# Earlier start of the first chunk, separate chains for values and key transposes, and another FFN pace in a one-core attention and FP4-FFN kernel

### What is the reference?

```python
def reference(x, ...):
    xn = layernorm(x)
    a = xn + global_latent_attn(rmsnorm(xn, norm1_w), ...)   # 16 heads of 8, 4 KV heads,
                                                             # K and V through a latent of 32, causal
    a = a + local_gqa_attn(rmsnorm(a, norm2_w), ...)         # window of 32 tokens, causal
    q = fp4_quant_dequant                                    # blocks of 16 along the last dim
    h = silu(q(xn) @ q(w_gate).T) * (q(xn) @ q(w_up).T)      # inner width 352
    return x + a + q(h) @ q(w_down).T
# attention: q and k get RoPE, then an RMS norm per head; softmax(q k / sqrt(8)) v, then wo
```

### What does the change do?

The first chunk of x is loaded as two halves, one from SyncE's queue and one from ScalarE's, each with a semaphore. The latent weights (`kvd`, `kvup`) and the query weight with `norm1_w` get semaphores of their own; before, every use of an attention weight waited for all eleven loads. The copies of the values out of the projection become items of their own (`vals`), for the first global and the last local chunk in a chain of their own; the weight steps and all key transposes become chains too. Before the first score units exist, VectorE takes only steps of five named chains. The global and the local norm roots get their own scratch buffers (`of_norm`), with the waits that this needs. The planner's ranks, patience, FFN pace and assumed load times change.

```diff
-JOB_BANK, JOB_SLACK = 6, 1.77
+JOB_BANK, JOB_SLACK = 6, 1.69
...
-PATIENCE = {"start": 1.06, "middle": 0.11, "tail": 0.13}
...
+VALUES_ASIDE = (("global", 0), ("local", NC - 1))
+FIRST_CHAINS = ("keys", "key_roots", "turned_global", "weights", "local")
+PATIENCE = {"start": 0.18, "middle": 0, "tail": 0.07}
+RANK = {"weights": 0.73, "vals": 2.64, "turns": 1.16, "between": 0.11, "post": 2.41, "final": 0.1, "local": 2.87,
+        "local_last": 2.11, "keys_soon": 0.34, "keys": 2.17, "ffn_late": 2.76, "ffn": 2.29, "downs_held": 0.1,
+        "downs": 3, "qk": 1.28, "qk_early": 1.56, "pv": 2.71, "pv_single": 1.53, "pv_lag": 3}
...
-HELP_SLOW = 2.93
-SAME_MODE, SCORES_AHEAD, PV_HOLD = 0.92, 0, 6
+HELP_SLOW = 0.13
+SAME_MODE, SCORES_AHEAD, PV_HOLD = 0.83, 1.79, 0
...
-HELP_LATE, HELP_BUSY = -0.22, 1.23
+HELP_LATE, HELP_BUSY = -0.36, 1.98
...
-FFN_FROM, FFN_TO = 76.59, 118.77
-BLOCK_PACE, KEYS_LEAD = 1.43, 97.94
-X_LOADED = (4.8, 5.6, 6.3, 7.0)
-WEIGHTS_LOADED, FFN_LOADED = 7.0, 9.0
+FFN_FROM, FFN_TO = 143.93, 93.92
+BLOCK_PACE, KEYS_LEAD = 2.14, 76.71
+X_LOADED, HALF_LOADED = (3.1, 6.0, 6.8, 7.6), 3.4
+LATENT_LOADED, WEIGHTS_LOADED, FFN_LOADED = 4.7, {"w_q": 5.4, "w_local": 7.0}, 10.4
...
 def prep(k, c):
-    items = [("norm", k, c), ("turn_x", k, c)] + [("proj", k, c, i) for i in range(n_proj(c))]
-    if k == "local":
-        items.append(("projv", c))
-    return items + [("rope", k, c)] + [
-        x for gp in range(GROUP_PAIRS) for x in (("q_turn", k, c, gp), ("k_turn", k, c, gp))]
+    halves = range(n_proj(c))
+    items = [("norm", k, c), ("turn_x", k, c)]
+    if (k, c) in VALUES_ASIDE:
+        items += [("proj", k, c, i) for i in halves]
+    else:
+        items += [x for i in halves for x in (("proj", k, c, i), ("vals", k, c, i))]
+        if k == "local":
+            items.append(("projv", c))
+    return items + [("rope", k, c)] + [("q_turn", k, c, gp) for gp in range(GROUP_PAIRS)]
...
+    aside = {f"values_{k}": [("vals", k, c, i) for i in range(n_proj(c))] + [("projv", c)] * (k == "local")
+             for k, c in VALUES_ASIDE}
+    key_turns = {f"turned_{k}": [("k_turn", k, c, gp) for c in range(NC) for gp in range(GROUP_PAIRS)] for k in ("global", "local")}
...
-        waiting = self.next_block < RG * len(self.quads) and self.scores_left(t) < JOB_SLACK
+        waiting = self.rank is RANK and self.next_block < RG * len(self.quads) and self.scores_left(t) < JOB_SLACK
...
+        if self.rank is RANK_TAIL and self.help_step(t, 1e9, True):
+            return True
...
         for name in self.chains:
+            if not self.units and name not in FIRST_CHAINS:
+                continue
...
+        of_norm = {k: [sb(f"{n}_norm_{k}", [P, 2 * CT]) for n in ("na", "nt", "nu")] for k in KINDS}
...
-            sp.dma_start(x_sb[:, chunk(0), :], x_v[:, chunk(0), :]).then_inc(x_loaded[0], 16)
-            sp.dma_start(kvd_raw[:], g_kv_down).then_inc(attn_w_loaded, 16)
-            sp.dma_start(kvup[:, 0:KC], g_k_up).then_inc(attn_w_loaded, 16)
-            sp.dma_start(kvup[:, KC:2 * KC], g_v_up).then_inc(attn_w_loaded, 16)
-            sp.dma_start(wq_raw["global"][:], g_wq).then_inc(attn_w_loaded, 16)
...
+            sp.dma_start(x_sb[:, 0:SIZES[0] // 2, :], x_v[:, 0:SIZES[0] // 2, :]).then_inc(x_loaded[0], 16)
+            sp.dma_start(kvd_raw[:], g_kv_down).then_inc(latent_w_loaded, 16)
+            sp.dma_start(kvup[:, 0:KC], g_k_up).then_inc(latent_w_loaded, 16)
+            sp.dma_start(wq_raw["global"][:], g_wq).then_inc(query_w_loaded, 16)
...
         def _(act):
+            act.dma_start(x_sb[:, SIZES[0] // 2:SIZES[0], :], x_v[:, SIZES[0] // 2:SIZES[0], :]).then_inc(half_loaded, 16)
+            act.dma_start(kvup[:, KC:2 * KC], g_v_up).then_inc(latent_w_loaded, 16)
             act.dma_start(rope_sb[:], rope_tables).then_inc(rope_loaded, 16)
...
                 if kind == "w_turn":
-                    pe.wait_ge(attn_w_loaded, 16 * 11)
+                    pe.wait_ge(latent_w_loaded, 16 * 3)
...
                 if kind == "w_q":
-                    dve.wait_ge(attn_w_loaded, 16 * 11)
+                    dve.wait_ge(query_w_loaded, 16 * 2)
```

More of the change, by code:

```diff
@@ L55 @@
 MODE_SWITCH = {"qk": 0.107, "pv": 0.14, "full": 0.1}
-PATIENCE = {"start": 1.06, "middle": 0.11, "tail": 0.13}
[L57 to L62, removed]
-HELP_SLOW = 2.93
-SAME_MODE, SCORES_AHEAD, PV_HOLD = 0.92, 0, 6
+VALUES_ASIDE = (("global", 0), ("local", NC - 1))
[4 more added lines that the diff above has]
+        "downs": 3, "qk": 1.28, "qk_early": 1.56, "pv": 2.71, "pv_single": 1.53, "pv_lag": 3}
+RANK_TAIL = {"vals": 2.25, "turns": 1.43, "between": 0.46, "post": 1.62, "final": 2.64, "local": 1.99,
+             "local_last": 0.18, "ffn_late": 0.1, "ffn": 2.02, "downs_held": 1.61, "downs": 1.65, "qk": 2.7,
+             "qk_early": 2.07, "pv": 1.1, "pv_single": 0.1, "pv_lag": 1.94}
+HELP_SLOW = 0.13
+SAME_MODE, SCORES_AHEAD, PV_HOLD = 0.83, 1.79, 0
 PE_LATE = 0.23
-HELP_LATE, HELP_BUSY = -0.22, 1.23
+HELP_LATE, HELP_BUSY = -0.36, 1.98
 IDLE, IDLE_END, IDLE_EACH = 0.7, 0.3, 0.22
@@ L185, in prep @@
 def prep(k, c):
-    items = [("norm", k, c), ("turn_x", k, c)] + [("proj", k, c, i) for i in range(n_proj(c))]
-    if k == "local":
-        items.append(("projv", c))
-    return items + [("rope", k, c)] + [
-        x for gp in range(GROUP_PAIRS) for x in (("q_turn", k, c, gp), ("k_turn", k, c, gp))]
+    halves = range(n_proj(c))
[7 more added lines that the diff above has]
+    return items + [("rope", k, c)] + [("q_turn", k, c, gp) for gp in range(GROUP_PAIRS)]
 def make_chains():
     keys = [x for c in range(NC) for x in prep("global", c) + [("xn", c)]]
-    keys[1:1] = [("w_turn",), ("w_q",), ("w_up",)]
+    weights = [("w_turn",), ("w_q",), ("w_up",)]
     between = [x for c in range(NC) for x in (("wo_turn", "global", c), ("wo", "global", c))]
@@ L206, in make_chains @@
     roots = {k: [("root", k, c) for c in range(NC)] for k in ("global", "local")}
-    return {"key_roots": roots["global"], "value_roots": roots["local"], "turns": [], "between": between, "post": post, "local": local, "keys": keys, "ffn": ffn, "downs": downs, "final": final}
+    aside = {f"values_{k}": [("vals", k, c, i) for i in range(n_proj(c))] + [("projv", c)] * (k == "local")
+             for k, c in VALUES_ASIDE}
+    key_turns = {f"turned_{k}": [("k_turn", k, c, gp) for c in range(NC) for gp in range(GROUP_PAIRS)] for k in ("global", "local")}
+    return {**aside, **key_turns, "weights": weights, "key_roots": roots["global"], "value_roots": roots["local"], "turns": [], "between": between, "post": post, "local": local, "keys": keys, "ffn": ffn, "downs": downs, "final": final}
 RSQRT, QUANT_END = 9, 9
@@ L306, in steps @@
         n = min(2, SIZES[c] - 2 * half)
-        return [(one(n * (QC + KC)), (), act(n * (QC + KC)))] + [(0.19, (), act(32) + 0.09)] * n
+        return [(one(n * (QC + KC)), (), act(n * (QC + KC)))]
+    if kind == "vals":
+        return [(0.19, (), act(32) + 0.09)] * min(2, SIZES[item[2]] - 2 * item[3])
     if kind == "projv":
@@ L400, in pe_ready @@
         if kind == "w_turn":
-            return WEIGHTS_LOADED
+            return LATENT_LOADED
         if kind == "w_up":
@@ L411, in pe_ready @@
             c = item[1]
-            t = max(self.seen("DVE", ("proj", "local", c, i)) for i in range(n_proj(c)))
+            t = max(self.seen("DVE", ("vals", "local", c, i)) for i in range(n_proj(c)))
             if c >= LOCAL_BUFS and self.quads_done <= self.last_quad.get(("local", c - LOCAL_BUFS, GROUP_PAIRS - 1), 1e9):
@@ L441, in step_ready @@
         if kind == "norm" and item[1] == "global":
-            t = X_LOADED[min(item[2], len(X_LOADED) - 1)]
+            t = HALF_LOADED if item[2] == 0 and op == SIZES[0] // 2 else X_LOADED[min(item[2], len(X_LOADED) - 1)]
+            if op == 2 * SIZES[item[2]] + 1 and item[2]:
+                t = max(t, self.seen("DVE", ("root", "global", item[2] - 1)))
         elif kind == "norm":
             t = self.seen("DVE", ("wo", "global", item[2]))
+            if op == 1 and item[2]:
+                t = max(t, self.seen("DVE", ("root", "local", item[2] - 1)))
         elif kind == "xn":
@@ L448, in step_ready @@
             t = self.seen("DVE", ("proj",) + item[1:] + (n_proj(item[2]) - 1,))
+            if op == SQUARES and item[2]:
+                t = max([t] + [self.seen("PE", ("k_turn", item[1], item[2] - 1, gp)) for gp in range(GROUP_PAIRS)])
         elif kind == "gate":
@@ L465, in step_ready @@
         elif kind in ("w_q", "w_local"):
-            t = WEIGHTS_LOADED
+            t = WEIGHTS_LOADED[kind]
         elif kind == "quant_w":
@@ L475, in step_ready @@
                 t = max(t, self.seen("DVE", ("rope", item[1], item[2] - 1)))
-            if op:
-                t = max(t, self.seen("DVE", ("root",) + item[1:3]))
+        elif kind == "vals":
+            t = max(self.seen("DVE", ("proj",) + item[1:]), self.seen("DVE", ("root",) + item[1:3]))
         elif kind == "root":
```

(74 more changed lines are left out.)

4 lines of the change are left out of this document (2 added, 2 removed).

### What does the profiler show before the change?

One profiled execution on the slowest core, in us unless ns is written; L12 is line 12 of the kernel. 1 busy time (PEld: TensorE's weight loads), 2 busy tenths in 40 slices (PEclk: granted clock), 3 DMA queues, 4 the chain that ended last, 5 costly groups with the idle time before them and its releaser, 6 DMA issues.

```text
span 338.3 us, 10744 instructions
## 1 busy us (share of the span) xinstructions
PE 324.3 (96%) x4510; PEld 166.3 (49%) x4510; DVE 271.2 (80%) x735; ACT 296.6 (88%) x349; POOL 9.6 (3%) x34
## 2 busy tenths in 40 slices
PE   7999999999989999889999999999999999999995
PEld 2545454545534543445445545544445544478554
DVE  2998999999999986798976449725659977399994
ACT  1269989999999999999999999999999999984450
POOL 7300000000000000000000000000000000000000
PEclk9999999999999999999999999999999999999999
DMA  6200000000000000000000000000000000001021
GB/s 190 67 3 2 2 1 5 2 2 2 2 3 3 2 2 0 2 3 4 3 2 0 2 2 2 2 4 2 0 2 2 2 2 3 3 2 35 0 64 31
DMA packets 6676, 3.89 MB, mean 11 GB/s; under 512 B 1062, under 2 KB 6502, under 8 KB 6630
## 3 DMA queue, kind: packets, MB, share of 16 engines
q1 hardware_dynamic: 5766, 2.73, 2.9%
q10 hardware_dynamic: 864, 0.49, 0.5%
HBM read 2.17 MB, written 1.05 MB: 10 GB/s over the span
## 4 chain that ended last, share of the span: by engine, by line
PE 63%; DVE 25%; ACT 7%; issue 4%; POOL 0%; ACTq 0%; DVEq 0%; POOLq 0%
PE o_acc L1265 30%; PE scores L1225 9%; PE scores L1401 7%; ACT probs L1175 6%; PE scores L1291 5%; PE scores L1331 3%; DVE o_sb L1625 2%; PE scores L1420 2%; PE scores L1409 1%; PE scores L1361 1%; DVE QT_local L1688 1%; DVE qs L1467 1%; DVE q_tmp L1475 1%; PE scores L1375 1%; PE scores L1239 1%
## 5 line engine op out<-in xcount | busy, mean ns | idle before, releaser
L1175 ACT ACTIVATE probs<-scores 128x1024 f32<-128x1024 f32 (+1 forms) x295 | 271.0, 1055 | 4.8 <-PE scores L1230 2.5
L1265 PE MATMUL o_acc<-probs,Vg 128*32 128x256 f32 (+1 forms) x2304 | 144.0, 373 | 3.7 <-ACT probs L1175 2.3
L1265 PEld LDWEIGHTS o_acc<-probs,Vg 128*32 128x32 f32 x2304 | 60.9, 109 | 61.1 <-issue 22.2
L1225 PE MATMUL scores<-QT_global,KT_g 32*128 32x512 f16 (+3 forms) x640 | 53.7, 351 | 1.1 <-ACT probs L1175 0.5
L1225 PEld LDWEIGHTS scores<-QT_global,KT_g 32*128 32x128 f16 x640 | 14.3, 91 | 50.8 <-ACT probs L1175 40.0
L1291 PE MATMUL scores<-ident 128*128 128x512 f16 x128 | 32.4, 399 | 2.3 <-POOL ident L1069 1.9
L1760 DVE SCALAR_TENSOR_TENSOR h<-t_gate,scores 128x352 f32<-128x352 f32 x16 | 8.3, 517 | 27.6 <-ACT t_gate L1185 27.6
L1401 PE MATMUL scores<-wguT,xqT 128*128 128x352 f32 x64 | 26.8, 507 | 0.2
L1291 PEld LDWEIGHTS scores<-ident 128*128 128x128 f16 x128 | 12.3, 102 | 16.6 <-issue 3.9
L1765 DVE SCALAR_TENSOR_TENSOR h<-h,scores 128x352 f32<-128x352 f32 x16 | 8.3, 517 | 10.9 <-PE scores L1401 10.4
L1401 PEld LDWEIGHTS scores<-wguT,xqT 128*128 128x128 f32 x64 | 9.7, 188 | 7.3 <-issue 3.6
(11 more groups left out here) (195 smaller groups left out, 401.7 us busy)
## 6 DMA issues: line engine op xcount, KB each, us to landing
x_sb<-in_L_attn_hidden SPq DMA_DIRECT2D x4, 256.0 KB, 4.5
out<-x_sb SPq DMA_DIRECT2D x4, 256.0 KB, 2.3
rope_sb<-rope_tables ACTq DMA_DIRECT2D x1, 256.0 KB, 3.7
hq<-in_L_ffn_w_gate SPq DMA_DIRECT2D x1, 176.0 KB
hq<-in_L_ffn_w_up SPq DMA_DIRECT2D x1, 176.0 KB
wd_raw<-in_L_ffn_w_down SPq DMA_DIRECT2D x1, 176.0 KB, 4.8
l_wq_raw<-in_L_attn_l_wq ACTq DMA_DIRECT2D x1, 64.0 KB, 3.5
g_wq_raw<-in_L_attn_g_wq SPq DMA_DIRECT2D x1, 64.0 KB, 3.3
```

Source lines behind the costliest of these rows:

```text
L1175: nc.scalar.activation(probs[:, slot:slot + nb, 0:wide], scores[:, u["bank"]:u["bank"] + nb, 0:wide], ACT.Exp, scale=EXP_SCALE).then_inc(e ...
L1225: mm = nc.tensor.matmul(scores[:, banks[i], p.col:p.col + p.hi - p.lo], KT["global"][rows[i], p.g, 0, p.k0:p.k0 + P], qt[:, p.lo:p.hi], st ...
L1265: mm = nc.tensor.matmul(o_acc[RQ * i:RQ * (i + 1), lo:hi], v, probs[:, (RG * n + i) % RING, at:at + hi - lo], start=q.first and part == 0 ...
```

### What were the times without the change?

| what | value |
|---|---|
| time, median of 3 (lowest to highest) | 340.57 us (340.31 to 341.03) |
| profiled execution: time, span in the trace | 341.06 us, 338.3 us |
| TensorE (PE) busy | 324.3 us, 96% |
| ScalarE (ACT) busy | 296.6 us, 88%, of it exponentials (L1175) 271.0 us |
| VectorE (DVE) busy | 271.2 us, 80% |
| filler matmuls on the identity (L1291) | 128, 32.4 us of the PE time |
| chain that ended last, by engine | PE 63%, DVE 25%, ACT 7%, issue 4% |

### What happened to the run time?

New time over old: 0.9969, so close to no change.

The kernel after takes 339.62 us (median; 339.4 to 340.0), the kernel before 340.57 in the same comparison: ratio 0.9969, 95% interval 0.9956 to 0.9982. It is 0.3% faster; 335.6 was forecast, with a range that ended at 339.6. The profiled execution has a span of 337.5 us (338.3 before).

The account below looks back on a forecast made before the run. ScalarE was taken as the pace from 40 to 300 us and VectorE as the limit after. 340.6 - 3.3 (head) + 0.5 (middle) - 2.2 (tail) = 335.6 us, 8 times in 10 between 331.5 and 339.6.

Parts of the forecast that it names:

- The head: Start to first exponential: own semaphores, halved x load and moved value copies bring it from 24.07 to near 20.8, minus 3.3 us.
- The projection: In the head: its start moves from 10.72 to near 7.7 us, 3.0 us sooner.
- The head start arrives nearly whole: From 40 to 300 us ScalarE is the pace, so an earlier first exponential arrives nearly whole at that stretch's end.
- The middle: Scores and exponentials stay the same work; ScalarE may get more or fewer copies: plus 0.5 us.
- The tail: After 300 us: FFN blocks started with the scores leave fewer quantisations where VectorE limits; minus 2.2 us, least certain.
- The way to the slower side that was named: From 40 to 300 us: early FFN work delays exponentials by 2%, 5 us, tail unchanged: 342.3 us; slower given 0.12.

### Why was the prediction wrong?

The main cause: the earlier head is carried to the end microsecond for microsecond, as forecast, but the new instruction order behind it takes 1.5 us longer from the first exponential to the end. The two parts were measured apart, each with the other held (in brackets the first exponential of the profiled execution):

| | late head | early head |
|---|---|---|
| old order | 340.75 us (reference) [24.07] | 338.72 us, ratio 0.9942 (0.9926 to 0.9959) [22.16] |
| new order | 342.17 us, ratio 1.0048 (1.0022 to 1.0074) [24.66] | 339.62 us, ratio 0.9969 (0.9956 to 0.9982) [21.80] |

With the old order and only the loads, a shorter filler group and one FFN step moved, the kernel took 338.72 us, faster than the whole change. With the new order and only the head made late, it took 342.17, slower than before. The heads are not quite equal along a row or column, so the cleaner figure is the time from the first exponential to the end of the span: 314.2 us in the old order with either head, 315.7 in the new one with either.

*The head, forecast 24.07 to 20.8 us: right in kind, 1.0 us too large, its reason half right.* The forecast had the latent weights' transpose held until 8.29 us by eleven weight loads. The trace of the kernel before shows no such wait: the load issued last, at 3.63 us, took 3.4 us and so had landed at about 7.0, and the transpose came right behind 20 filler matmuls, a group that the planner sizes by an assumed landing (7.0 us before, 4.7 now) and an assumed 0.22 us each, where they took 0.33. TensorE's first filler group, kernel before and kernel after:

```profile
1.88 6.58 PE L1291 MATMUL scores<-ident 128*128 128x512 f16 x20 [1.88 <-POOL ident L1069]
```

```profile
1.88 3.65 PE L1340 MATMUL scores<-ident 128*128 128x512 f16 x10 [1.88 <-POOL ident L1113]
```

Both the semaphores and the shorter group changed here, and no run has one without the other. With the loads as they are issued now the old wait does bind: put back, it held the transpose until 9.33 us.

The projection was forecast at 7.7 us and starts at 7.51, partly by luck: x arrived 0.9 us sooner than allowed for (first statistics at 3.18 instead of 4.1) and was copied by 6.70, but the projection then waited, 0.39 us at the last, for VectorE to scale the latent weights. Behind it 0.94 us is lost. VectorE waits for the last of six attention weights to scale the local weights, in front of its copy of the projection, and that copy starts 0.65 us after the matmuls end (timeline of VectorE, kernel after):

```profile
9.03 0.34 DVE L1784 TENSOR_SCALAR l_wqkv<-l_wq_raw,n2w 128x128 f32<-128x128 f32 x1 [1.10 <-DMA l_wo_sb<-in_L_attn_l_wo]
...
9.73 0.48 DVE L1725 COPY raw_global<-scores 128x320 f32<-128x320 f32 x1
...
17.18 0.69 DVE L1670 COPY k_wide_global<-k_stack_global 128x2048 f16<-128x2048 f16 x1
...
19.32 0.68 DVE L1725 COPY KT_g<-scores 128x1024 f16<-128x1024 f16 x1
19.92 2.48 DVE L1747 STREAM_TRANSPOSE QT_global<-q_stack_global 128x512 f16<-128x512 f16 x4
```

The last three rows are the second part: VectorE now makes two key copies that ScalarE made before, in front of the query transposes. Those start 9.67 us after RoPE's first step (10.25), against 8.08 before (13.02 to 21.10); a shorter way from there to the first exponential (1.88 us instead of 2.97) gives part of it back.

*The head start arrives nearly whole: right.* With the order held and the head moved by 2.86 us, every later milestone moved by 2.84 to 2.86; with the old order it was 1.91 and 1.92. Each of the two orders kept its stage lengths to within 0.1 us when the start moved.

*The middle, forecast +0.5 us: the step that failed, +2.7 measured.* The prediction took the middle's length as ScalarE's work, unchanged but for a few copies. ScalarE's work did stay the same, and yet the middle got longer. From the second chunk's first exponential to the last dense ones (busy us of PE, PEld, DVE, ACT, POOL; kernel before, then kernel after):

```profile
48.98:302.35 253.37, 248.08 (x3621) 121.35 (x3622) 200.36 (x515) 250.66 (x287) 0.00 (x0) 1.00 0.01 2
```

```profile
47.33:302.80 255.47, 250.06 (x3619) 122.07 (x3619) 203.47 (x519) 250.67 (x288) 0.00 (x0) 1.00 0.01 3
```

ScalarE is busy for the same 250.7 us, and TensorE runs 64 gate and up matmuls and 60 down matmuls in both, but ScalarE's idle time grows from 2.71 to 4.80 us, which is the whole lengthening of that stage. So it is a matter of when the work comes, and TensorE, busy for 98% of the stage, has little room to make it up. With 48 us less of exponentials the span fell by 2.9 us, and with 12.7 us less of TensorE work by 3.2: neither engine alone sets the length.

Up to the second chunk's first exponential 0.62 us is lost. The first chunk's exponentials ran without a gap before and now come with three (timeline of ScalarE, kernel after):

```profile
24.42 1.94 ACT L1224 ACTIVATE probs<-scores 128x1024 f32<-128x1024 f32 x2 [0.69 <-PE scores L1288]
26.25 0.47 ACT L1174 ACTIVATE Vg<-scores,rs 128x32 f32<-128x32 f32 x2
27.23 3.90 ACT L1224 ACTIVATE probs<-scores 128x1024 f32<-128x1024 f32 x6 [0.51 <-PE scores L1288]
31.46 11.48 ACT L1224 ACTIVATE probs<-scores 128x1024 f32<-128x1024 f32 x18 [0.34 <-PE scores L1288]
```

The values, put aside, are copied at 23.95 (VectorE) and 26.25 us, and until then the projection's two PSUM banks stay taken. The second group of scores starts only at 23.88, behind the first exponentials: the planner puts it into the banks of the first group (0 to 3), where before half of it went into two others (4 and 5). The chunk is also cut into 28 exponentials instead of 20. From the first to the end of the last they take 21.14 us instead of 18.70; the stretch from there to the second chunk is 1.82 us shorter, which leaves the 0.62. That the banks are the reason is read from the trace and the order, and was not tried.

The other 2.10 us go behind 140 us. The windows of the kernel before:

```profile
60.00:140.00 80.00, 77.36 (x1182) 37.03 (x1182) 72.14 (x197) 79.59 (x90) 0.00 (x0) 1.00 0.01 2
140.00:260.00 120.00, 118.27 (x1599) 57.27 (x1598) 84.64 (x199) 119.02 (x137) 0.00 (x0) 1.00 0.01 2
```

and of the kernel after:

```profile
60.00:140.00 80.00, 76.83 (x1147) 36.10 (x1143) 66.58 (x189) 79.88 (x89) 0.00 (x0) 1.00 0.01 2
140.00:260.00 120.00, 118.63 (x1626) 59.28 (x1622) 92.67 (x209) 116.53 (x137) 0.00 (x0) 1.00 0.02 4
```

Up to 140 us ScalarE is full in both, and the kernel after is 2.57 us of exponentials ahead (111.17 against 108.60, of which 0.6 is the price of cutting the first chunk into more pieces). From 140 to 260 TensorE is as busy as before, but ScalarE's idle time grows from 0.98 to 3.47 us and its exponentials fall from 117.28 to 114.01: the lead is gone, and only 0.98 us is won back by 300. ScalarE's recorded waits there are all for TensorE, 2.8 us (0.4 before), and TensorE's own for VectorE only 0.4, so VectorE isn't what holds it. TensorE did other work there: 40 gate and up matmuls instead of 34 and 48 down matmuls instead of 43 were recorded, and 32 key transposes instead of 16, as up to 140 us only 8 gate and up matmuls were run instead of 15 and 32 key transposes instead of 48. The FFN's share of that is some 3 us of busy time, the transposes' 1.4. TensorE's time in that stretch does count: cutting its value matmuls only from about 140 us on gave 1.9 us of the 3.2 in the spans. Cutting them only before gave 1.1, so the early part isn't free either, and neither the placement of the FFN nor that of the key transposes was tried alone. That the FFN is the main part of what costs the 2.1 us is the likeliest reading, not a shown one.

The Trainium skill, page "Perfetto Trace Analysis", section "Identifying the Most-Contended Engine", warns that matmul busy time is no measure of how near a kernel is to its limit. The trace agrees: when ScalarE alone was relieved, the stage from the second chunk's first exponential to the last dense ones got shorter (255.47 to 252.66 us), and TensorE's busy time for the same 3619 recorded matmuls fell with it, from 250.06 to 249.22 us.

*The tail, forecast -2.2 us because early FFN work would fill VectorE's 53 free us of the middle: the reason failed, the sign held, -1.25 measured.* VectorE's busy time from 40 to 300 us rose only from 206.86 to 208.15 us, and it is as full as before from 310 to 320 (10.00 of 10 us). The FFN's first gate and up matmuls did come earlier on TensorE (119.37 us, before 123.15), but the bulk came later: 8 of 64 had run by 140 us, before 15. With `FFN_FROM` now above `FFN_TO` the planner counts the FFN as late from the start, but in the new rank table late FFN work is the less pressing kind (2.76 against 2.29; before 1.99 against 3), which fits its being held back. Of the gain 0.47 us lies ahead of the last four exponentials and was not traced to a cause, and 0.78 us lies behind their start. Before, TensorE waited there for the last quantised `h`, with the last value matmuls queued behind its transposes (kernel before, timeline of the tail):

```profile
327.63 0.89 DVE L1484 TENSOR_TENSOR hq<-q_tmp,qs 128x704 f32<-128x704 f32 x1
...
328.58 0.88 PE L1409 MATMUL scores<-ident,hq 128*128 128x128 f32 x6 [0.35 <-DVE hq L1484]
...
329.38 1.08 PE L1265 MATMUL o_acc<-probs,Vl 128*32 128x128 f32 x32
```

Now `hq` is ready 1.5 us earlier, and those value matmuls start as soon as their exponentials are there (kernel after):

```profile
326.13 0.88 DVE L1533 TENSOR_TENSOR hq<-q_tmp,qs 128x704 f32<-128x704 f32 x1
...
327.38 0.87 PE L1458 MATMUL scores<-ident,hq 128*128 128x128 f32 x6
...
328.38 1.08 PE L1314 MATMUL o_acc<-probs,Vl 128*32 128x128 f32 x32
```

*The way to the slower side that was named* (FFN work taking TensorE from the scores, 5 us) pointed at ScalarE waiting for TensorE in the dense stretch, which is what the trace shows. But the FFN work came there by being late, not early, the stage lost 2.1 us and not 5, and the tail did get shorter.

### What carries over to other kernels?

Where the instruction order is fixed at build time, cut the run at a few milestones in both traces and compare the stage lengths: here a gain at the head moved everything behind it one for one, and what was left over belonged to the new order. When a change brings both a shorter head and a new order, run each with the other held, since here a head 2.3 us shorter and an order 1.5 us longer hid in a span 0.8 us shorter. Before a late start is put down to a load, look whether the engine waited there at all or was running filler. Where two engines are both nearly full, don't estimate a stage by the fuller one; ask whether each stretch still has work of the other kind to fill its gaps.

### What did the runs show of the hardware?

The landing time of a small load changed with what was issued around it. The 16 KB latent weight landed in 3.8 us behind a 256 KB load of x and in 2.3 us with that load split over two queues (2.2 in the old order with the same loads); the halves of 128 KB landed in 2.4 and 2.7 us, and the first statistics started at 3.18 us where the forecast had allowed 4.1. The Trainium skill, page "SBUF — State Buffer", section "The DMA setup-cost knee", puts a transfer at about 2 us plus its bytes at 436 GB/s, which is 2.3 us for such a half (an estimate from that page); the two halves came out 0.1 and 0.4 us above it. The loads issued later took longer: from the kernel before to the kernel after `l_wo` went from 3.3 to 4.8 us and the whole chunks of x from 4.5 (median of four, the first included) to 6.5 (median of three), and `l_wo` is the load for which VectorE waited 1.10 us.

TensorE's granted clock stayed at 1.00, its 2.4 GHz level, in the windows of the kernel before and of the kernel after up to 300 us, so no difference of the middle told here comes from the clock.
